# Graph layer with mixture of experts: shorter pieces of projection between the adjacency's groups

### Which function is being tuned?

```python
xn = _layernorm(x, axis=-1)
h = jnp.einsum('ni,oi->no', feat, W)
msgs = h[row] * edge_weight[:, None]
out = jax.ops.segment_sum(msgs, col, num_segments=num_nodes)
...
qkv = (x @ W_qkv).reshape(b, s, 3, NH, HD)
q_prime = jax.nn.elu(q @ random_matrix) + 1.0
k_prime = jax.nn.elu(k @ random_matrix) + 1.0
kv = jnp.einsum('bshd,bshf->bhdf', k_prime, v)
```

### What was edited?

In each tile the products of xn and Kf are split in two, with group 4 between them; q is projected in two halves, behind groups 5 and 6, into bank 4 (PA) in place of bank 5. TensorE's waits on QT and H_lo move to match. ScalarE copies the next tile's turned rows ahead of q_min and q_exp. On VectorE the norm of the next tile moves from step 4 to step 5, and QT from step 6 to step 7.

```diff
--- before.py
+++ after.py
@@ -578,32 +578,39 @@
                         last = mm(ps, xnT[:, k, :], Wcat[:, k, cols], start=(k == 0), stop=(k == KD - 1))
                     return last
 
-                if not first:
-                    pe.wait_ge(qt_ready, i)
                 project(PB[0:TP, 0:NF], slice(D, D + NF), range(KD)).then_inc(k_out, 1)
                 G_(1)
                 if not first:
-                    pe.wait_ge(h_lo_ready, i)
+                    pe.wait_ge(qt_ready, i)
                 project(PA[0:TP, :], slice(0, D), (0, 1))
                 G_(2)
                 project(PA[0:TP, :], slice(0, D), (2, 3)).then_inc(h_out, 1)
                 G_(3)
                 pe.wait_ge(kf_ready, i + 1)
-                for k in range(KD):
-                    mm(PGT[k // 2][:, (k % 2) * NF:(k % 2 + 1) * NF], xn[:, k * P:(k + 1) * P], Kf[:],
-                       start=(first and k % 2 == 0), stop=False, skip_group_check=True)
+
+                def xn_by_k(ks):
+                    for k in ks:
+                        mm(PGT[k // 2][:, (k % 2) * NF:(k % 2 + 1) * NF], xn[:, k * P:(k + 1) * P], Kf[:],
+                           start=(first and k % 2 == 0), stop=False, skip_group_check=True)
+
+                def project_q(m):
+                    for k in range(KD):
+                        last = mm(PA[:, m * TP:(m + 1) * TP], Mq[:, k, m * P:(m + 1) * P], xnT[:, k, :],
+                                  start=(k == 0), stop=(k == KD - 1))
+                    return last
+
+                xn_by_k((0, 1))
+                G_(4)
+                xn_by_k((2, 3))
                 for m in range(2):
                     last = mm(PKS[:, m:m + 1], Kf[:, m * P:(m + 1) * P], ones_f[0:TP, :],
                               start=(first and m == 0), stop=False, skip_group_check=True)
                 last.then_inc(kv_out, 1)
-                G_(4)
-                for m in range(2):
-                    for k in range(KD):
-                        last = mm(PB[:, m * TP:(m + 1) * TP], Mq[:, k, m * P:(m + 1) * P], xnT[:, k, :],
-                                  start=(k == 0), stop=(k == KD - 1))
-                last.then_inc(q_out, 1)
                 G_(5)
+                pe.wait_ge(h_lo_ready, i + 1)
+                project_q(0)
                 G_(6)
+                project_q(1).then_inc(q_out, 1)
                 if not last_one:
                     turn_xn(i + 1)
                 G_(7)
@@ -684,6 +691,7 @@
 
 
             pe.wait_ge(gt_ready, 2)
+            pe.wait_ge(qt_ready, T)
             pe.wait_ge(v_in, 16)
             for b in range(4):
                 for k in range(KD):
@@ -883,9 +891,11 @@
 
             PT, PA, PB, PGT, PKS, PKT = bank[3], bank[4], bank[5], (bank[6], bank[7]), bank[2], bank[4]
 
-            with act.Fori(0, T) as i:
+            def take_xn(i):
                 act.wait_ge(xnT_out, i + 1)
                 av(xnT[:], PT[:, 0:KD * TP].rearrange("p (k t) -> p k t", k=KD), ACT.Copy).then_inc(xnT_ready, 1)
+
+            def tile_turn(i, last_one):
                 act.wait_ge(k_out, i + 1)
                 av(k_min[:], PB[0:TP, 0:NF], ACT.Relu, scale=-1.0).then_inc(kmin_ready, 1)
                 act.wait_ge(kmin_ready, i + 1)
@@ -893,9 +903,16 @@
                 act.wait_ge(h_out, i + 1)
                 av(H_hi[:, ds(i, 1), :].rearrange("p a d -> p (a d)"), PA[0:TP, :], ACT.Copy).then_inc(h_ready, 1)
                 act.wait_ge(q_out, i + 1)
-                av(q_min[:], PB[:, 0:2 * TP], ACT.Relu, scale=-1.0).then_inc(qmin_ready, 1)
+                if not last_one:
+                    take_xn(i + 1)
+                av(q_min[:], PA[:, 0:2 * TP], ACT.Relu, scale=-1.0).then_inc(qmin_ready, 1)
                 act.wait_ge(qmin_ready, i + 1)
                 av(q_exp[:], q_min[:], ACT.Exp, scale=-1.0).then_inc(qexp_ready, 1)
+
+            take_xn(0)
+            with act.Fori(0, T - 1) as i:
+                tile_turn(i, False)
+            tile_turn(T - 1, True)
 
 
             act.wait_ge(kv_out, T)
@@ -1184,12 +1201,12 @@
                         dve.wait_ge(kexp_ready, i + 1)
                         v.scalar_tensor_tensor(out=Kf[:], in0=PB[0:TP, 0:NF], scalar=0.0, in1=k_exp[:],
                                                op0=ALU.max, op1=ALU.add).then_inc(kf_ready, 1)
-                    if s == 4 and not last_one:
+                    if s == 5 and not last_one:
                         dve.wait_ge(kv_out, i + 1)
                         norm_tile(i + 1)
-                    if s == 6:
+                    if s == 7:
                         dve.wait_ge(qexp_ready, i + 1)
-                        v.scalar_tensor_tensor(out=QT[:, :, ds(i * TP, TP)], in0=PB[:, 0:2 * TP].rearrange("p (m t) -> p m t", m=2),
+                        v.scalar_tensor_tensor(out=QT[:, :, ds(i * TP, TP)], in0=PA[:, 0:2 * TP].rearrange("p (m t) -> p m t", m=2),
                                                scalar=0.0, in1=q_exp[:].rearrange("p (m t) -> p m t", m=2),
                                                op0=ALU.max, op1=ALU.add).then_inc(qt_ready, 1)
                     add_group(i * GPI + s, s)
```

### What did one profiled run look like?

The page is one execution under the profiler, slowest core; times in us unless marked ns, Lnnn a source line. Parts: engine busy times, 40 slices in busy tenths (PEclk is TensorE's granted clock), DMA queues, the critical chain, the costliest instruction groups (busy, mean ns, idle before and its releaser), DMA issues.

```text
span 710.3 us, 14044 instructions
## 1 busy us (share of the span) xinstructions
PE 628.6 (88%) x4512; PEld 561.5 (79%) x4512; DVE 549.4 (77%) x1245; ACT 337.6 (48%) x718; POOL 161.2 (23%) x182
## 2 busy tenths in 40 slices
PE   2998999998999999962478999999999999999993
PEld 2877777777777777751258899999999999999992
DVE  4499999999745656549977959888897979798851
ACT  2531111121243343323016658686886958586841
POOL 4500000000000000010013404436361625345341
PEclk9699999999999999985558999999999999999997
DMA  8900000000001111134043573967767695949511
GB/s 237 253 1 1 0 0 0 0 0 0 3 0 59 34 53 43 44 111 183 0 146 115 191 244 121 285 205 245 239 212 247 197 316 176 303 154 279 179 23 22
DMA packets 43935, 87.38 MB, mean 123 GB/s; under 512 B 2510, under 2 KB 2673, under 8 KB 43908
## 3 DMA queue, kind: packets, MB, share of 16 engines
q1 hardware_dynamic: 40367, 80.80, 34.1%
q0 software_dynamic: 3072, 6.13, 4.3%
q10 hardware_dynamic: 468, 0.10, 0.1%
HBM read 78.85 MB, written 8.18 MB: 123 GB/s over the span
## 4 chain that ended last, share of the span: by engine, by line
PE 63%; DVE 21%; issue 8%; ACT 2%; DVEq 2%; DMA 1%; POOL 1%; SPq 0%; ACTq 0%; POOLq 0%
PE bank L787 18%; PE bank L788 12%; PE bank L578 8%; PE bank L660 5%; PE bank L550 5%; DVE pre L1520 3%; PE bank L602 3%; PE bank L593 3%; DVE parts L1482 2%; DVE hid L1495 2%; PE bank L526 2%; DMA raw_qk<-in_L_mix_W_qkv_dram 1%; DVE slot1h L1466 1%; DVE X L1291 1%; PE bank L781 1%
## 5 line engine op out<-in xcount | busy, mean ns | idle before, releaser
L997 ACT ACTIVATE parts<-raw 128x512 fp32r<-128x512 f32 x256 | 142.4, 618 | 33.4 <-PE bank L788 30.2
L787 PE MATMUL bank<-xgT,parts 128*128 128x376 f32 x512 | 151.7, 339 | 3.2 <-DVE pre L1520 1.8
L787 PE MATMUL bank<-hid,parts 128*128 128x376 f32 x512 | 152.0, 338 | 1.4 <-DVE pre L1520 1.4
L788 PE MATMUL bank<-xgT,parts 128*128 128x256 f32 x512 | 144.0, 281 | 0.0
L788 PE MATMUL bank<-hid,parts 128*128 128x256 f32 x512 | 143.9, 281 | 0.0
L1482 DVE TENSOR_TENSOR parts<-raw,parts 128x512 fp32r<-128x512 f32 x192 | 122.8, 681 | 24.3 <-ACT parts L997 23.0
L787 PEld LDWEIGHTS bank<-xgT,parts 128*128 128x128 f32 x512 | 97.3, 190 | 4.1 <-DVE pre L1520 2.3
L787 PEld LDWEIGHTS bank<-hid,parts 128*128 128x128 f32 x512 | 96.2, 188 | 3.7 <-DVE pre L1520 3.2
L788 PEld LDWEIGHTS bank<-xgT,parts 128*128 128x128 f32 x512 | 98.9, 193 | 0.0
L788 PEld LDWEIGHTS bank<-hid,parts 128*128 128x128 f32 x512 | 96.7, 189 | 0.0
L468 POOL TENSOR_TENSOR parts<-raw,parts 128x512 fp32r<-128x512 f32 x32 | 41.3, 1290 | 179.2 <-ACT parts L997 179.2
(11 more groups left out here) (245 smaller groups left out, 918.5 us busy)
## 6 DMA issues: line engine op xcount, KB each, us to landing
raw<-in_L_ffn_w_dram SPq DMA_DIRECT2D x64, 1024.0 KB, 6.2
out_dram<-X SPq DMA_DIRECT2D x10, 250.0 KB
xn_rows<-xn_t SPq DMA_DIRECT2D x10, 250.0 KB
X<-in_x_dram SPq DMA_DIRECT2D x1, 2240.0 KB
raw_qk<-in_L_mix_W_qkv_dram SPq DMA_DIRECT2D x1, 2048.0 KB, 9.0
raw_g<-in_L_gnn_W_dram SPq DMA_DIRECT2D x1, 1024.0 KB, 18.3
Wv<-in_L_mix_W_qkv_dram SPq DMA_DIRECT2D x1, 1024.0 KB, 21.4
Wo<-in_L_mix_W_out_dram SPq DMA_DIRECT2D x1, 1024.0 KB, 21.8
```

Of the source, the lines that this page charges most:

```text
L787: mm(ps[:, 0:2 * SLOTS], parts[:, slot, 0, row, cols], moving, start=start, stop=False, skip_group_check=True)
L788: return mm(ps[:, 0:WIDE], parts[:, slot, 1, row, cols], moving[:, 0:WIDE], start=False, stop=stop, skip_group_check=True)
L997: av(parts[:, c % WR, 0, j, :], raw[:, c % WR, j, :], ACT.Copy).then_inc(w_hi_ready, 1)
```

### How fast was the old version?

| | |
|---|---|
| time, median of 3 | 712.21 us (712.07 to 716.51) |
| profiled execution, its time | 712.01 us |
| its span | 710.3 us |
| PE busy | 628.6 us (88%) |
| DVE busy | 549.4 us (77%) |
| ACT busy | 337.6 us (48%) |
| POOL busy | 161.2 us (23%) |

### What happened to the run time?

The kernel needs nearly the same time, 0.49% less.

The changed kernel takes 709.98 us (median of 20) against 712.67 us for the kernel before in the same session. The ratio is 0.9951, with a 95% interval of 0.9928 to 0.9974: a gain of 3.5 us, between 1.9 and 5.1. The medians differ by 2.7 us and the means, 714.05 and 710.52 us, by 3.5: the 20 times of the kernel before fall in two clusters, eleven from 710.7 to 713.1 and nine from 715.3 to 719.6 us. The profiled execution has a span of 707.6 us against 710.3.

A forecast was written before the change was run, and what follows sets the result against it. In the first phase VectorE and TensorE keep each other busy, with VectorE needing about 15.1 of 15.25 us a tile. From 712.2 us, minus 1.3 for VectorE's waits and 0.4 at the phase's end: 710.5 us, range 708.9 to 712.2.

The forecast's parts named there:

- VectorE's wait, called 0.13 us a tile: First phase, VectorE's add behind TensorE's groups after q: of 0.30 us idle, 0.17 is fixed, leaving 0.13 us a tile recoverable.
- 15.1 us a tile for VectorE's own pace: First phase: VectorE needs about 15.1 us a tile by itself, against 15.25 us a tile before the change.
- the term of 1.3 us for ten tiles: First phase: gain from removing VectorE's waits for TensorE, 0.13 us a tile, 1.3 us for ten tiles.
- a gap that it held to be fixed: VectorE: gaps of 0.17 us ahead of every add with no other operation in front, taken as not recoverable.
- its 0.97 us ahead of group 0 remains idle: TensorE before the next tile's first group: 0.97 us stays idle, as VectorE needs about 15.1 us a tile.
- a net 0.4 us: End of first phase: TensorE saves a 0.33 us wait and some earlier delay, less later q and GT copy; 0.4 us gained.
- The predicted counter-effect: End of first phase: q's second half comes later and ScalarE copies GT only behind q_exp; no separate size given.
- The feared loss: TensorE's turned rows, right behind q's second half, wait for xn: at 0.2 us a tile, 714 us; xn expected 0.7 us ahead.

### Why was the prediction right, and which term was too small?

**The direction was right, and so was the kind of mechanism.** The forecast was that the change removes no work and gives back VectorE's short waits for TensorE, 15.25 us a tile coming down to VectorE's own pace, and that the time moves from 712.2 to 710.5 us. Measured was a gain of 3.5 us (1.9 to 5.1), 709.98 us. The forecast gain of 1.7 us, 0.2%, was about half of it. That the number came so close is partly the small size of the change: most of the 15.25 us was never in question, and the forecast did not name the closed chain below that sets it.

**The main cause.** Before, one closed chain set the time of a tile. In one tile of that trace TensorE took 12.06 us from its group 0 (146.53) to its group 5 (158.59), because all of q's projection stood ahead of group 5. The add of that group started 0.84 us later (159.43), the add of group 6 another 1.84 us later with QT ahead of it (161.27), and this add frees the bank for the next group 0 (0.52 us, 161.79). That makes 15.26 us. These rows of the kernel before show groups 0 and 5 (first and last) and, between them, the adds of groups 3 and 4 with the norm, which come up below:

```profile
146.53 0.70 PE L550 MATMUL bank<-key_w,src1h 128*128 128x90 bf16 x12 [0.97 <-DVE A L1148]
...
155.47 0.37 DVE L1148 TENSOR_TENSOR A<-A,bank 125x210 f32 x1
...
156.98 0.54 DVE L1163 TENSOR_SCALAR xn<-X,mv,rstd 125x512 f32 x1
157.54 0.37 DVE L1148 TENSOR_TENSOR A<-A,bank 125x210 f32 x1
...
158.59 1.24 PE L550 MATMUL bank<-key_w,src1h 128*128 128x90 bf16 x24
```

The change cuts the chain twice. QT behind the add takes 0.15 us out: with TensorE's order of before and all else as changed, a tile took 15.10 us, and QT's is the only step of the chain that differs. q behind group 5 takes 1.8 us out (10.28 us from group 0 to group 5), and the chain is no longer the longest; the tile takes 14.93 us. That is about VectorE's own pace: over eight tiles only 0.3 us of idle time ahead of its adds is put down to TensorE. Nine tiles of 0.33 us are the 2.95 us that the traces show.

**The step that was mis-sized: VectorE's wait, called 0.13 us a tile, was 0.33 us.** The forecast took 15.1 us a tile for VectorE's own pace; it is at most 14.93. In the sum this was the term of 1.3 us for ten tiles; the traces show 2.95 us over nine. Two readings failed.

- The forecast took the marked 0.30 us ahead of group 5's add and subtracted 0.17 us, a gap that it held to be fixed for every add with no other operation ahead of it. That gap belongs to two adds of eight. In the first two steps of the loop VectorE's queue has one more register operation between the load of the add's address and the add (18 of them in the trace, 40 ns each, for nine passes of the loop). The second step, a plain one, takes 1.77 us, a plain step elsewhere in the loop 1.69 us with no gap marked. In the changed kernel's last tile, outside the loop and without the extra operation, the second step took 1.51 us and the later plain ones 1.50 and 1.51. With half of q left out of the kernel before, group 5's add came 1.70 us behind the one before it rather than 1.90: the wait was 0.20 us.
- The forecast counted only idle time marked as a wait for TensorE. Two more losses had no mark at all. The step with the norm took 2.07 us before and 1.97 after; the step with H_lo 2.15 and 2.11. With the 0.20 us these 0.10 and 0.04 make 0.34 us, against the 0.33 measured.

Start to start of VectorE's adds, in us, of the steps that differ (the other five agree to 0.03; each is read in one tile, to 0.01 or 0.02):

| step with | before | after |
|---|---|---|
| H_lo, add of group 3 | 2.15 | 2.11 |
| the norm (add of group 4 before, 5 after) | 2.07 | 1.97 |
| nothing (add of group 5 before, 4 after) | 1.90 | 1.69 |

**Why the norm's wait leaves no mark.** The norm waits for TensorE's products with Kf, and this wait holds VectorE's queue while key_w, issued ahead, still runs. So the engine looks busy; what is late is the queue behind it, first the norm's register operations (156.4 us before, right behind the products' end at 156.34) and then the load of the next add's address (156.7). The norm itself starts on time, 0.63 us behind key_w in both kernels, but the add follows it by 0.56 us before and by 0.46 after. From VectorE's queue (DVEq) in the kernel before:

```profile
L1163 DVEq FUSED_REGOPS  x2: 53/79/105, 156.4 to 156.5; - x2
...
L1144 DVEq TENSOR_LOAD <-first_dst x1: 314/314/314, 156.7 to 156.7; - x1
```

The Trainium skill, Perfetto Trace Analysis, section "Sequencer-only Instruction (DRAIN, etc)", says that its semaphore wait sits on the sequencer, which fetches the next instruction only afterwards, and that the profile reports just the execution. The trace agrees: no wait is drawn, and the operations behind it start late. With everything changed but the norm put back to step 4, where it waits for products that now end later, the effect grew large. The norm started at 144.74 us and the address load only at 144.8, the add 0.91 us behind the norm, a tile took 15.53 us, and the kernel had no gain left (ratio to before 0.9992, 0.9967 to 1.0018), with only 0.37 us marked, as "issue". So the move of the norm to step 5 goes with the split of the products: without it the split costs all that the rest brings. With the products whole, as in the kernel before, the norm at step 4 cost only the 0.10 us.

**TensorE's idle time was not there to be won, but not all of it stayed.** The forecast said that its 0.97 us ahead of group 0 remains idle, since VectorE needs its time by itself. After the change 0.53 us is left of it, and the tile shortened by 0.33, not by 0.97. A look at TensorE alone would have promised over 9 us (0.97 us in each of ten tiles).

**The end of the phase.** Forecast was a net 0.4 us, measured 0.58 us: from group 3 of the last tile to the products of GT 8.92 us before and 8.34 after. The predicted counter-effect is there, as these products now wait for ScalarE's copy of GT. It costs less than is saved.

**The feared loss did not come.** The forecast named one way to a slower end: TensorE's turning of the next tile's rows (xn), now right behind q's second half, might wait for them. In the trace of the changed kernel xn ends at 157.29 and the turning starts at 157.75 us, with no idle time marked. The margin is 0.46 us rather than the 0.7 us forecast.

**What the title of the change promises is not what works.** With both splits undone, groups 4 and 5 back to back and q whole behind group 5, a tile took 14.92 us and the kernel had a ratio of 0.9940 (0.9912 to 0.9968) to before. The shorter pieces bring nothing measurable; the place of q and of QT does.

### What carries over to other kernels?

Where two engines hand buffers to and fro, write down the closed chain of one turn from the start times: from the group that a freed buffer starts, through the work of one engine, to the operation that frees the buffer again. If it adds up to the period, anything taken out of it counts, up to the next longest chain (here 15.26 us; then 15.06, through the products that the norm waits for, which held a tile when half of q was left out; then VectorE's own 14.93). And measure waits from start to start of like steps, not by the idle time that is marked: a wait on a queue that runs ahead of its engine shows up as a later start of what follows.

### What did the runs show of the hardware?

- Loading an add's address into a register takes VectorE's queue 0.30 us (81 loads, median 305 ns, 297 to 555) and register operations around it (0.05 and 0.19 us). Behind running work it is hidden (1.69 us from add to add); behind a norm that waited, the add starts 0.91 us after the norm, in place of 0.46.
- Like steps of an unrolled loop body need not cost the same: the first two adds of a pass have one more register operation each (40 ns), and the second step took 1.77 us against 1.69 for plain steps further on. That the operation is the cause is likely, as the difference is gone in the tile outside the loop (1.51 and 1.50 us), but no run took it out alone.
